# A macaron block with gated delta attention: q0 split in two, the transposes of one tile given to the DMA queue, and FFN weights staged in the homes of wp and wg

## The chip, the cores and the metric

The kernel runs on all 8 cores of one Trainium2 chip. Each core computes one element of the batch (8192 tokens of 1024 channels), and no core needs anything of another. The metric is the device time of the slowest core in microseconds (us), the median of several runs.

## The reference

One layer, three residual steps, each on the layer norm of its input (the reference in short, with its own names):

```
x = x + 0.5 * ffn(layernorm(x))
x = x + attn(layernorm(x))
x = x + 0.5 * ffn(layernorm(x))

ffn(h)  = h @ W.T + b + h @ (up_aux @ lora_up @ lora_down @ down_aux).T
attn(h): q, k, v = short_conv(h @ Wq.T), short_conv(h @ Wk.T), short_conv(h @ Wv.T)   # 4 taps
         beta = sigmoid(h @ Wbeta.T),  gk = -exp(A_log) * softplus(h @ Wgk.T + dt_bias)
         q, k = l2norm(q), l2norm(k);  g = silu(h @ Wgate.T)
         per token:  S = S * exp(gk);  S = S + beta * k (v - k S);  o = q S / 8
         return (rmsnorm(o) * g) @ Wproj.T
```

There are 16 query heads, 4 key and value heads, and a head has 64 channels.

## The kernel before, in words

**Tiles and periods.** The 8192 tokens of a core are 64 tiles of 128 (`NT`, `TL`). The program runs over periods `p` from -2 to 67, and in each period five tiles are in work at different stages: `n1 = p+1` is in the first FFN, `a = p` in the projections of attention, `q = p-1` in the chunk's triangular solve, `s = p-2` in the recurrence of the state, and `w = p-3` in the output projection and the second FFN. Each engine has its own program, written out by hand in this order; semaphores tie them together, and an instruction that waits holds all that stands behind it on its engine.

**TensorE** runs in a period: the small products with `wbg` (L511), `kv`, the first step of the solve `p_e0` (L400), `q0`, then steps of the solve (`p_level`), of the state (`s_values`, `s_state`, `s_second`) and of the output projection (`wp0`, `wp1`), the convolutions (L335, L352) from shifted copies `tapA`/`tapB`, `q1`, the first FFN of the next tile (`f10`, `f11`), the gates `g0`, `g1`, the second FFN (`f20`, `f21`), `p_wk` (L436) and `p_kq` (L446), eight transposes of the next tile's normalised input `hb2` (L361, kind `t2`), and `p_first` (L378 to L392), which opens the solve of the next period. The large products go through three banks of PSUM (`D`, `ND` = 3) in turn, so that each group waits until the third one before it has been read out. `DENSE` lists the groups.

**The other engines.** VectorE adds products to the residual tile `xr` (L669) and takes statistics (L674, L782), updates the solve (L687), forms `U` (L693), the state (L700, L703), `tg` (L708), `og` (L789) and the masked scores `attn` (L716), and copies the transposes of `t2` out of PSUM into `hT2` (L802). `p_first` writes the PSUM that `attn` reads, so it waits for `attn`. ScalarE normalises (L817, one per tile and layer norm), copies raw projections out, and computes `EE`, `nWk` (L920) and the sigmoids. GpSimd computes the reciprocal deviations (L951 to L955), adds the bias to `xr` (L960) and does elementwise work of the solve (`Dm`, `bm`, `DbS`). SyncE issues all transfers of the periods from one queue: `hT1` and `hT3` by transposing DMAs (L1085, L1116), the taps (L1073, L1075), the output (L1094) and the next `x` (L1104).

**The start.** Ahead of the periods the low rank product is added to the FFN's weights: eight blocks of `ffn_WT` (512 KB each) are loaded one behind the other into the six `xr` buffers (L1056, L1057), TensorE forms the low rank part of a block in two halves (L304), and VectorE adds them into `wf` (L651). Meanwhile GpSimd's queue has loaded `wbg`, `wkv`, `wq`, `wg` and `wp` with a cast from float32 to bfloat16. Only when `wf` is complete are the `x` tiles loaded into the `xr` buffers (L1063); before any period starts, TensorE, ScalarE and GpSimd wait until the constants have landed and `dg` is made (`s_init`).

## Time and profile before

| | us |
|---|---|
| median of 3 runs (2128.8 to 2130.53) | 2130.43 |
| the profiled execution | 2134.38 |
| its span, slowest core (core 4) | 2132.8 |
| spans of the 8 cores | 2119.6 to 2132.8 |
| TensorE busy | 1919.1 (90%) |
| TensorE's weight loads | 1347.1 (63%) |
| VectorE busy | 1396.4 (65%) |
| ScalarE busy | 1134.4 (53%) |
| GpSimd busy | 1475.8 (69%) |
| DMA queue of SyncE, share of 16 engines | 30.6% |

The profile is of one execution, with times from the start of the span. "Idle before" is the time for which an engine stood still ahead of an instruction, with what ended it. A matmul's end is modelled: consecutive ones overlap, so that a group's starts, not its ends, tell how long it holds TensorE. A few matmul records are missing; where eight matmuls of 512 columns stand as "x7", one is not recorded.

### The profile page before, as it was taken

The numbers are of one execution on the slowest core, as the hardware profiler recorded it, in microseconds if no ns is written. First come the engines' busy times: TensorE is split into PE (matmuls) and PEld (weight loads), VectorE is DVE, ScalarE is ACT, GpSimd is POOL, SyncE is SP. The second block draws the span as 40 slices with busy tenths as digits, with TensorE's granted clock in tenths as the row PEclk, the third lists the DMA queues.
The fourth block names the chain that finished last, engine by engine and source line by source line (L and its number), as shares of the span: only waits on it lengthen the run. The fifth ranks groups of instructions, "written<-read, shape, count | busy, mean of one in ns | idle before, by whom it ended". The sixth has DMA issues, their size and how long they took to land.

```text
span 2132.8 us, 85272 instructions; the slowest of 8 cores (2119.6 to 2132.8 us)
## 1 busy us (share of the span) xinstructions
PE 1919.1 (90%) x31130; PEld 1347.1 (63%) x31380; DVE 1396.4 (65%) x2907; ACT 1134.4 (53%) x2178; POOL 1475.8 (69%) x2124
## 2 busy tenths in 40 slices
PE   1278999999999999999999999999999999999985
PEld 0166666666666666666666666666666666666652
DVE  1235767677677767676777677666777776667653
ACT  0045555555555555655555555555555555565541
POOL 1146777777777777777777777777777777777753
PEclk9989999999999999999999999999999999999997
DMA  9512223433332333333323332333243333323311
GB/s 173 137 36 47 72 68 91 87 66 78 92 82 66 83 92 82 65 84 87 78 66 92 87 75 70 92 83 74 75 92 82 65 83 92 82 63 86 82 42 45
DMA packets 224183, 170.40 MB, mean 80 GB/s; under 512 B 152714, under 2 KB 203018, under 8 KB 223776
## 3 DMA queue, kind: packets, MB, share of 16 engines
q1 hardware_dynamic: 218208, 157.27, 30.6%
q0 software_dynamic: 5568, 7.67, 2.5%
q8 instruction: 261, 4.28, 0.9%
q14 instruction: 146, 1.20, 0.2%
HBM read 53.95 MB, written 33.55 MB: 41 GB/s over the span
## 4 chain that ended last, share of the span: by engine, by line
PE 59%; DVE 13%; issue 9%; DVEq 5%; DMA 5%; ACT 3%; ACTq 2%; SPq 2%; POOLq 1%; POOL 1%
PE D L326 20%; PE D L318 19%; DVE xr L669 3%; DMA xr<-ffn_WT 3%; PE PP L411 3%; DVEq L673 2%; PE D L335 2%; DVE st L674 2%; DVEq L661 2%; ACTq L838 2%; DVE gr L681 2%; DVE Sbd L700 2%; DVE st L782 2%; PE O L468 1%; PE PP L415 1%
## 5 line engine op out<-in xcount | busy, mean ns | idle before, releaser
L318 PE MATMUL D<-wf,hT 128*128 128x512 bf16 x1861 | 450.5, 384 | 46.0 <-DMA hT<-hb 27.5
L669 DVE TENSOR_TENSOR xr<-xr,D 128x512 f32<-128x512 f32 x384 | 262.1, 683 | 227.1 <-PE D L318 226.6
L817 ACT ACTIVATE hb<-xr,rs 128x1024 bf16<-128x1024 f32 x192 | 236.7, 1233 | 223.9 <-POOL rs L955 223.9
L318 PEld LDWEIGHTS D<-wf,hT 128*128 128x128 bf16 x2048 | 184.0, 98 | 236.4 <-issue 51.5
L960 POOL TENSOR_TENSOR xr<-xr,biasb 128x1024 f32<-128x1024 f32 x128 | 301.4, 2355 | 6.3 <-ACT hb L817 6.1
L326 PE MATMUL D<-hT,wq 128*128 128x128 bf16 x4096 | 256.7, 222 | 0.0
L326 PE MATMUL D<-hT,wg 128*128 128x128 bf16 x4096 | 254.2, 221 | 0.0
L852 ACT ACTIVATE EE<-PP 128x512 bf16<-128x512 f32 x256 | 152.8, 597 | 179.2 <-PE PP L415 157.3
L326 PEld LDWEIGHTS D<-hT,wg 128*128 128x128 bf16 x4096 | 232.3, 99 | 19.4 <-issue 12.9
L326 PEld LDWEIGHTS D<-hT,wq 128*128 128x128 bf16 x4096 | 240.6, 99 | 4.2
L318 PE MATMUL D<-wp,og 128*128 128x512 bf16 x961 | 230.7, 382 | 3.5 <-ACT EE L852 0.2
L967 POOL TENSOR_TENSOR gate<-gr,sg 128x512 bf16<-128x512 f32 x128 | 162.6, 1271 | 97.9 <-ACT sg L841 97.9
L744 DVE SCALAR_TENSOR_TENSOR zs<-z,zl 128x4 f32<-128x4 f32 x64 | 121.5, 1898 | 150.8 <-ACT zl L876 150.8
L951 POOL TENSOR_SCALAR rs<-mv 128x1 f32<-128x1 f32 x192 | 42.9, 223 | 221.2 <-DVE mv L663 215.7
L674 DVE BATCH_NORM_STATS2 st<-xr 128x6 f32<-128x512 f32 x256 | 177.8, 694 | 24.5 <-issue 0.4
L823 ACT ACTIVATE raw<-D 128x512 bf16<-128x512 f32 x192 | 113.3, 590 | 133.7 <-PE D L326 133.7
L318 PEld LDWEIGHTS D<-wp,og 128*128 128x128 bf16 x1024 | 95.1, 98 | 106.7 <-issue 14.2
L687 DVE TENSOR_TENSOR St<-PP,St 128x256 bf16<-128x256 f32 x256 | 105.0, 410 | 69.9 <-PE PP L426 69.5
L1017 POOL TENSOR_TENSOR qt<-qc,EG 128x512 bf16<-128x512 bf16 x128 | 146.3, 1164 | 0.0
L830 ACT ACTIVATE qc<-D 128x512 bf16<-128x512 f32 x128 | 76.2, 595 | 124.3 <-PE D L335 124.1
L953 POOL TENSOR_TENSOR rs<-rs,cst_s 128x1 f32<-128x1 f32 x192 | 109.0, 568 | 29.9 <-issue 2.5
L326 PE MATMUL D<-hT,wkv 128*128 128x128 bf16 x2048 | 126.2, 220 | 0.0
(153 smaller groups left out, 4223.8 us busy)
## 6 DMA issues: line engine op xcount, KB each, us to landing
xr<-x SPq DMA_DIRECT2D x64, 512.0 KB, 4.4
out<-xr SPq DMA_DIRECT2D x64, 512.0 KB, 3.0
tapA<-raw SPq DMA_DIRECT2D x192, 65.5 KB, 2.0
tapB<-raw SPq DMA_DIRECT2D x192, 65.5 KB, 2.1
tapA<-raw SPq DMA_DIRECT2D x192, 65.4 KB, 2.1
tapB<-raw SPq DMA_DIRECT2D x192, 65.4 KB, 2.1
xr<-ffn_WT SPq DMA_DIRECT2D x8, 512.0 KB, 8.6
wq<-wqT POOLq DMA_DIRECT2D x1, 2048.0 KB, 35.8
```

What stands on the lines that cost most here:

```text
L318: i = e.matmul(out=D[b][:, :], lhsT=act_T[:, cb, :], rhs=w[:, cb * C + nh * 512: cb * C + (nh + 1) * 512], start=(cb == 0), stop=(cb == 7))
L326: i = e.matmul(out=D[b][:, blk * 128:(blk + 1) * 128], lhsT=w[:, cb * width + (first + blk) * 128: cb * width + (first + blk + 1) * 128], ...
L669: e.tensor_tensor(out=half, in0=half, in1=D[b][:, :], op=Alu.add).then_inc(s_dfree[b], 1)
L674: e.bn_stats(out=st[k][:, nh * 6:(nh + 1) * 6], in_=xr[n % XB][:, nh * 512:(nh + 1) * 512])
L744: e.scalar_tensor_tensor(out=zs[:, 0:4], in0=z8[:, 0:4], scalar=0.0, in1=zl[:, 0:4], op0=Alu.max, op1=Alu.add)
L817: e.activation(out=hb[k][:, :], in_=xr[n % XB][:, :], func=Act.Identity, scale=rs[k][:, 1:2], bias=rs[k][:, 2:3]).then_inc(s_hb[k], 1)
L823: e.activation(out=raw[n % 2][:, FIRST[kind]:FIRST[kind] + 4, 3:131], in_=D[b][:, :], func=Act.Copy).then_inc(s_raw[kind], 1)
L852: e.activation(out=EE[k % 2][:, :, :, :], in_=PB[:, :], func=Act.Copy).then_inc(s_EE, 1)
L953: e.tensor_tensor(out=rs[k][:, 1:2], in0=rs[k][:, 0:1], in1=cst[:, 1:2], op=Alu.pow)
L960: e.tensor_tensor(out=xr[n % XB][:, :], in0=xr[n % XB][:, :], in1=biasb[:, :], op=Alu.add).then_inc(s_xb[k], 1)
L967: e.tensor_tensor(out=gate[n % 2][:, nh * 4:(nh + 1) * 4, :], in0=gr[nh][:, :], in1=sg[nh][:, :], op=Alu.mult).then_inc(s_gate, 1)
L1017: i = e.tensor_tensor(out=qt[q % 2][:, p2 * 4:(p2 + 1) * 4, :], in0=qc[q % 2][:, p2 * 4:(p2 + 1) * 4, :], in1=EG[q % 2][:, p2 * 128:(p2 + ...
```

## The change

**In the start.** All eight blocks of `ffn_WT` are asked for at once, each with a semaphore of its own (`ldwf[0..7]`), into `stage` and `stage2`, which are the memory of `wp` and `wg` seen as float32. The first tile of `x` is asked for ahead of them, the second behind them, the tiles 2 to 5 one in each of the periods -1 to 2. GpSimd asks for `wbg` and `wkv` when the fourth block has landed, for `wq` in two halves when the eighth has, for `wg` when `wf` is complete, and for `wp` in period 0. The statistics of tile 0 stand ahead of the low rank products on VectorE, and `dg` is made in period -1, behind tile 1's statistics; the waits for `s_init` are moved to the first convolution. The bias has its own semaphores (`ldb`, `s_bias`).

**In every period.** (1) `t2` is gone: the eight transposes on TensorE and the copy on VectorE give way to a transposing DMA from SyncE's queue into one of two buffers `hTa`, and the bank rotation has 14 groups instead of 15. (2) `q0` is cut in two halves of 16 matmuls, with `p_e0` between them. (3) On ScalarE `nWk` stands ahead of the normalisation of `hb2`. (4) On SyncE the taps of `q0` stand ahead of the output store.

```diff
-                 ("f11", 1), ("cq1", 0), ("g0", 0), ("f20", -3), ("g1", 0), ("t2", 1), ("f21", -3)]
+                 ("f11", 1), ("cq1", 0), ("g0", 0), ("f20", -3), ("g1", 0), ("f21", -3)]
...
                     feature_major("kv", a, wkv, 512, 0)
+                if live(a):
+                    b = open_group("q0", a)
+                    feature_blocks(b, range(0, 2), a, wq, C, 0)
                 if live(q):
                     p_e0(q)
                 if live(a):
-                    feature_major("q0", a, wq, C, 0)
+                    feature_blocks(b, range(2, 4), a, wq, C, 0).then_inc(s_dfull[b], 1)
...
-                if live(n1):
-                    e.wait_ge(s_hb["2"], upto(n1))
-                    transposes(n1)
...
         def dve_program(e):
+            e.wait_ge(ldx[0], 16)
+            for nh in range(2):
+                e.bn_stats(out=st["1"][:, nh * 6:(nh + 1) * 6], in_=xr[0][:, nh * 512:(nh + 1) * 512])
...
-                e.wait_ge(ldwf, 16 * (cb + 1))
+                e.wait_ge(ldwf[cb], 16)
...
-                if live(n1):
-                    b = bank_of("t2", n1)
-                    e.wait_ge(s_dfull[b], nth("t2", n1) + 1)
-                    e.tensor_copy(out=hT["2"][:, :, :], in_=Db[b][:, :]).then_inc(s_hT["2"], 1)
...
         def gp_program(e):
+                if p == -2:
+                    e.wait_ge(ldwf[3], 16)
+                    weights("wbgT", wbg, ldkv, 8, 0, 8)
+                    weights("wkvT", wkv, ldkv, 512, 0, 512)
+                    e.wait_ge(ldwf[7], 16)
+                    weights("wqT", wq, ldq, C, 0, 512)
+                    weights("wqT", wq, ldq, C, 512, 512)
+                    e.wait_ge(s_wf, 16)
+                    weights("wgT", wg, ldg, C, 0, C)
+                if p == 0:
+                    weights("wpT", wp, ldp, C, 0, C)
...
         def sp_program(e):
-                if cb >= XB:
-                    e.wait_ge(s_wf, 2 * (cb - XB + 1))
-                if cb >= 1:
-                    e.wait_ge(ldwf, 16 * cb)
-                e.dma_start(out=xr[cb % XB][:, :], in_=dr["ffn_WT"][cb * 128:(cb + 1) * 128, :]).then_inc(ldwf, 16)
+                st_ = (stage if cb < 4 else stage2)[:, (cb % 4) * C:(cb % 4 + 1) * C]
+                e.dma_start(out=st_, in_=dr["ffn_WT"][cb * 128:(cb + 1) * 128, :]).then_inc(ldwf[cb], 16)
...
+                if live(n1):
+                    e.wait_ge(s_hb["2"], n1 + 1)
+                    if n1 >= 2:
+                        b = bank_of("g1", n1 - 2)
+                        e.wait_ge(s_dfull[b], nth("g1", n1 - 2) + 1)
+                    e.dma_start_transpose(out=hTa[n1 % 2][:, :, :], in_=hb["2"][:, :]).then_inc(s_hT["2"], 16)
```

On TensorE, from `p_kq` to `p_first` at the end of one period and on to `q0` in the next, before (`D<-wf,hT` is the second FFN, `SB<-wbg` opens the period):

```order
L318 MATMUL D<-wf,hT 128x512 x8
L446 MATMUL PP<-qc,kvc 64x256 x8
L326 MATMUL D<-hT,wg 128x128 x32
L361 MATMUL D<-ident_s,hb 128x128 x8
L378 MATMUL PP<-kvc 64x64 x8
...
L318 MATMUL D<-wf,hT 128x512 x8
L511 MATMUL SB<-wbg,hT 128x8 x8
L326 MATMUL D<-hT,wkv 128x128 x32
L400 MATMUL PP<-id_s,EE 64x64 x8
L326 MATMUL D<-hT,wq 128x128 x32
```

And the same place now:

```order
L322 MATMUL D<-wf,hT 128x512 x8
L446 MATMUL PP<-qc,kvc 64x256 x8
L333 MATMUL D<-hTa,wg 128x128 x32
L378 MATMUL PP<-kvc 64x64 x8
...
L322 MATMUL D<-wf,hT 128x512 x8
L511 MATMUL SB<-wbg,hTa 128x8 x8
L333 MATMUL D<-hTa,wkv 128x128 x32
L333 MATMUL D<-hTa,wq 128x128 x16
L400 MATMUL PP<-id_s,EE 64x64 x8
L333 MATMUL D<-hTa,wq 128x128 x16
```

The transposes are gone, and `p_e0` (L400) has half of `q0` ahead of it. On ScalarE, between the row sums of the state's step (`cc`) and the first sigmoid (`sg`), before:

```order
L915 ACTIVATE cc<-lnv 128x128 [waits s_cb]
L817 ACTIVATE hb<-xr,rs 128x1024 [waits s_rs2,s_hT2]
L920 ACTIVATE nWk<-PP 128x2x2x64 [waits s_wk]
L837 ACTIVATE sg<-gr 128x512 [waits s_gate,s_gr]
L839 ACTIVATE sg<-sg,cst_s 128x512
```

And now:

```order
L922 ACTIVATE cc<-lnv 128x128 [waits s_cb]
L925 ACTIVATE nWk<-PP 128x2x2x64 [waits s_wk]
L824 ACTIVATE hb<-xr,rs 128x1024 [waits s_rs2,s_hT2]
L844 ACTIVATE sg<-gr 128x512 [waits s_gate,s_gr]
L846 ACTIVATE sg<-sg,cst_s 128x512
```

`nWk` and the normalisation have changed places. On SyncE's queue, from the second tap group of a period to the first of the next, now (before, the output stood ahead of the four taps that wait for `s_rawq0`, and the row with `hTa` was not there):

```order
L1094 DMA tapA<-raw 64x524 [waits s_dfull1,s_rawq0]
L1096 DMA tapA<-raw 64x523
L1094 DMA tapB<-raw 64x524
L1096 DMA tapB<-raw 64x523
L1120 DMA out<-xr 128x1024 [waits s_x3]
L1125 DMA xr<-x 128x1024 [waits stored4]
L1094 DMA tapA<-raw 64x524 [waits s_dfull1,s_rawq1]
...
L1139 DMA_TRANSPOSE hT<-hb 128x8x128 [waits s_hb3,s_dfull2]
L1145 DMA_TRANSPOSE hTa<-hb 128x8x128 [waits s_hb2,s_dfull1]
L1106 DMA_TRANSPOSE hT<-hb 128x8x128 [waits s_hb1,s_dfull2]
```

The load of `x`, which waits until the store has landed, now follows the store at once, shortly ahead of `q1`'s taps.

## Rows read from the trace of the kernel before

**Rows 1.** First 130 us: start, duration, engine, line, operation, count [idle before]
```profile
15.94 1.28 DVE L651 SCALAR_TENSOR_TENSOR wf<-xr,D 128x512 bf16<-128x512 f32 x2 [0.98 <-PE D L304]
16.77 1.18 PE L304 MATMUL D<-og,qt 50*128 50x512 bf16 x2 [0.52 <-DVE wf L651]
...
86.83 6.23 PE L318 MATMUL D<-wf,hT 128*128 128x512 bf16 x16 [17.37 <-DMA hT<-hb]
...
96.73 1.24 ACT L817 ACTIVATE hb<-xr,rs 128x1024 bf16<-128x1024 f32 x1 [13.83 <-POOL rs L955]
...
100.39 0.36 PE L511 MATMUL SB<-wbg,hT 128*128 128x8 bf16 x8 [1.16 <-DVE hT L802]
```

**Rows 2.** Waits in the first 100 us: us in total, times, longest
```profile
DVE wf L651 <- DMA xr<-ffn_WT: 47.6, 7, 7.8
```

**Rows 3.** Stretches: length, busy us (count) per engine, granted clock, DMA share, GB/s
```profile
78.00:82.00 4.00, 0.00 (x0) 0.00 (x0) 0.96 (x3) 0.34 (x1) 1.08 (x3) 1.00 1.02 396
1000.00:1100.00 100.00, 96.30 (x1625) 68.03 (x1635) 72.73 (x151) 56.26 (x109) 75.25 (x111) 1.00 0.34 89
```

**Rows 4.** DMA issues of the whole run: count, size, us to landing
```profile
wkv<-wkvT POOLq DMA_DIRECT2D x1, 1024.0 KB, 20.5
```

**Rows 5.** The matmuls that open a period: duration, first and last start
```profile
L511 PE MATMUL SB<-wbg,hT x512: 166/166/170, 100.4 to 2036.2; 128*128 128x8 bf16 x171
```

**Rows 6.** TensorE in one steady period, in order of time
```profile
1017.12 1.67 PE L318 MATMUL D<-wf,hT 128*128 128x512 bf16 x7 [0.16 <-issue]
1019.27 0.41 PE L446 MATMUL PP<-qc,kvc 64*64 64x256 bf16 x8 [0.47 <-ACT nWk L920]
...
1021.41 0.61 PE L361 MATMUL D<-ident_s,hb 128*128 128x128 bf16 x8
1021.95 0.26 PE L378 MATMUL PP<-kvc 64*64 64x64 bf16 x8
...
1024.79 1.95 PE L326 MATMUL D<-hT,wkv 128*128 128x128 bf16 x32
1026.97 0.31 PE L400 MATMUL PP<-id_s,EE 64*64 64x64 bf16 x8 [0.23 <-DVE EE L737]
...
1032.36 0.25 PE L476 MATMUL SB<-U,Kd 64*64 64x64 bf16 x4
```

**Rows 7.** Waits of TensorE from 400 to 1600 us: total, times, longest
```profile
PE PP L446 <- ACT nWk L920: 16.4, 39, 0.5
PE PP L400 <- DVE EE L737: 11.0, 39, 0.6
...
PE D L335 <- DMA tapB<-raw: 2.2, 4, 0.8
```

**Rows 8.** VectorE in the same period
```profile
1010.75 0.69 DVE L669 TENSOR_TENSOR xr<-xr,D 128x512 f32<-128x512 f32 x1 [2.09 <-PE D L318]
...
1019.80 1.42 DVE L716 TENSOR_TENSOR attn<-PP,Dm 128x256 bf16<-128x256 f32 x4
...
1029.03 2.33 DVE L744 SCALAR_TENSOR_TENSOR zs<-z,zl 128x4 f32<-128x4 f32 x1 [2.32 <-ACT zl L876]
1031.28 0.15 DVE L746 SCALAR_TENSOR_TENSOR zs<-z,zl 128x4 f32<-128x4 f32 x1
1031.36 0.41 DVE L693 TENSOR_TENSOR U<-SB,bb 64x256 bf16<-64x256 f32 x1
```

**Rows 9.** GpSimd in the same period
```profile
1028.99 2.34 POOL L960 TENSOR_TENSOR xr<-xr,biasb 128x1024 f32<-128x1024 f32 x1
```

**Rows 10.** ScalarE in the same period
```profile
1017.51 1.24 ACT L817 ACTIVATE hb<-xr,rs 128x1024 bf16<-128x1024 f32 x1 [1.61 <-POOL rs L955]
1018.65 0.36 ACT L920 ACTIVATE nWk<-PP 128x256 bf16<-128x256 f32 x1
```

**Rows 11.** The 128 transposing DMAs, of `hT1` and `hT3`
```profile
DMA to landing us min/median/max: 3.0/3.1/4.9
```

**Rows 12.** SyncE's queue, the load of x
```profile
1034.28 0.52 SPq L1104 DMA_DIRECT2D xr<-x  x1
```

More of the change, by code:

```diff
@@ L165, in build_program @@
         hb = {k: sb("hb" + k, [128, C], BF16) for k in "123"}
-        hT = {k: sb("hT" + k, [128, 8, 128], BF16) for k in "123"}
+        hT = {k: sb("hT" + k, [128, 8, 128], BF16) for k in "13"}
+        hTa = [sb(f"hTa{i}", [128, 8, 128], BF16) for i in range(2)]
         st = {k: sb("st" + k, [128, 12], F32) for k in "123"}
@@ L233, in build_program @@
         s_x3 = sem("s_x3")
+        s_set = sem("s_set")
+        s_bias = sem("s_bias")
+        ldb = sem("ldb")
+        ldwf = [sem(f"ldwf{i}") for i in range(8)]
         s_gr = sem("s_gr")
@@ L323, in feature_major, with feature_blocks @@
                 b = open_group(kind, n)
-                for blk in range(4):
+                feature_blocks(b, range(4), n, w, width, first).then_inc(s_dfull[b], 1)
+            def feature_blocks(b, blks, n, w, width, first):
+                for blk in blks:
                     for cb in range(8):
@@ L327, in feature_major @@
                                      lhsT=w[:, cb * width + (first + blk) * 128: cb * width + (first + blk + 1) * 128],
-                                     rhs=hT["2"][:, cb, :], start=(cb == 0), stop=(cb == 7))
-                i.then_inc(s_dfull[b], 1)
+                                     rhs=hTa[n % 2][:, cb, :], start=(cb == 0), stop=(cb == 7))
+                return i
             def conv_channels(b, blks, first):
@@ L355, in conv_kv @@
                                          start=(pair == 0), stop=(pair == 1))
-                i.then_inc(s_dfull[b], 1)
-            def transposes(n):
-                b = open_group("t2", n)
-                for cb in range(8):
-                    i = e.matmul(out=Db[b][:, cb * 128:(cb + 1) * 128], lhsT=hb["2"][:, cb * 128:(cb + 1) * 128],
-                                 rhs=ident[:, :], start=True, stop=True, is_transpose=True)
                 i.then_inc(s_dfull[b], 1)
@@ L510, in pe_program @@
                     for cb in range(8):
-                        i = e.matmul(out=SB[:, 384:392], lhsT=hT["2"][:, cb, :], rhs=wbg[:, cb * 8:(cb + 1) * 8],
+                        i = e.matmul(out=SB[:, 384:392], lhsT=hTa[a % 2][:, cb, :], rhs=wbg[:, cb * 8:(cb + 1) * 8],
                                      start=(cb == 0), stop=(cb == 7))
@@ L778, in dve_program @@
                     s_level(q, 5)
-                if live(m):
+                if live(m) and m > 0:
                     e.wait_ge(ldx[m % XB], 16 * (m // XB + 1))
@@ L939, in gp_program, with weights @@
                 e.dma_start(out=dst, in_=dr[name][:, :]).then_inc(ldlora, 16)
-            e.dma_start(out=wbg[:, :].rearrange("p (b w) -> p b w", b=8),
-                        in_=dr["wbgT"].rearrange("(b p) w -> p b w", p=128)).then_inc(ldkv, 16)
-            for name, t_sb, sm in [("wkvT", wkv, ldkv), ("wqT", wq, ldq), ("wgT", wg, ldg), ("wpT", wp, ldp)]:
-                e.dma_start(out=t_sb[:, :].rearrange("p (b w) -> p b w", b=8),
-                            in_=dr[name].rearrange("(b p) w -> p b w", p=128)).then_inc(sm, 16)
-            e.wait_ge(ldm, 16 * NLDM)
-            e.wait_ge(s_init, 1)
+            def weights(name, t_sb, sm, width, first, count):
+                e.dma_start(out=t_sb[:, :].rearrange("p (b w) -> p b w", b=8)[:, :, first:first + count],
+                            in_=dr[name].rearrange("(b p) w -> p b w", p=128)[:, :, first:first + count]).then_inc(
+                                sm, 16)
+            e.wait_ge(s_set, 1)
             def rstd(k, n):
@@ L985, in gp_program @@
                 if live(n1):
+                    if n1 == 0:
+                        e.wait_ge(s_bias, 1)
                     add_bias("1", n1)
```

78 lines of the change are left out of this document (46 added, 32 removed).

## The prediction

> **What bounds the kernel now.** I read the stretches first. In a steady 100 us TensorE is busy for 96.30 us, VectorE for 72.73, GpSimd for 75.25, the DMA engines for about a third, all at a granted clock of 1.00 (2.4 GHz) [rows 3]. So a steady period lasts as long as TensorE's own work and its few waits, and a gain must take away a group of matmuls or a wait in front of one. The opening matmuls of the 64 periods run from 100.4 to 2036.2 us [rows 5], 30.7 us a period on average; the remaining 96.6 us are the tail. That leaves 100.4 us of start, 4.7% of the span, in which TensorE has nearly nothing to do. The waits of that stretch name the cause: VectorE stands for 47.6 us waiting for blocks of `ffn_WT` [rows 2], one at a time. The start is a chain of transfers, the periods a chain of TensorE with gaps. I price the two apart.
>
> **The start.** Now every block is on its way from the beginning, so I ask how fast the chain goes without the load. VectorE's first pair of sums starts at 15.94; the product for the next block starts 0.83 us later, at 16.77 [rows 1]. Half of the 1.18 us of that pair brings the next sum, with a hand-off of about 0.1: 0.83 + 0.59 + 0.1 = 1.5 us a block. The eighth pair would thus start at 15.94 + 7 x 1.5 = 26.4 and end at 27.7. Ahead of it come two delays: tile 0's statistics stand on VectorE before the low rank copies, while one bias multiplication has gone, an estimate of +1 us from two passes over 512 columns at the 0.69 us that such a pass takes [rows 8], less one; and the last two constants that open VectorE's program are asked for behind two FFN blocks, an estimate of +1. `wf` is complete at about 30 us. Is the load itself faster? At 78 to 82 us plain loads of `x` move at 396 GB/s on this core while the other cores load too [rows 3]; 4.2 MB of FFN weights and 1 MB of `x` take 13 us at that rate, and land by about 18. At half that rate they would land by 31 and hold the chain by 2 or 3 us, which I keep for the range.
>
> What was behind `wf` is no longer behind it: the `x` load, its statistics, normalisation and transposing of tile 0 lie beside the sums. The first FFN therefore starts at about 30.2 instead of 86.83. From there to the first period took 100.39 - 86.83 = 13.56 us [rows 1]. In it the last step, from the end of the normalisation (96.73 + 1.24 = 97.97) to the opening matmul, was 2.4 us through TensorE and VectorE; through the DMA it is the issue, 3.1 us to landing [rows 11] and hand-offs, 3.9 us: +1.5. The first period opens at 30.2 + 13.6 + 1.5 = 45.3, a gain of **55 us**. The casting loads must keep up: `wkv` took 20.5 us while four others and the FFN weights shared the engines [rows 4], and is now asked for at about 14, so by 35 at the worst and needed at 45. `wq` follows, needed 2 us later; `wg` is needed some 18 us into the period. `dg` is 3.4 us of VectorE beside the new transfer. Bounds for the start: 48 us (loads at half rate, or `wq` late) to 60.
>
> **The period, part by part.** (1) The transposes hold TensorE from 1021.41 to 1021.95 [rows 6]: -0.54 us. VectorE's copy of 0.7 us stood behind `attn`, off this path. (2) `nWk` first. ScalarE was idle for 1.61 us before the normalisation [rows 10] and `nWk` needs 0.36, so it fits into idle time and delays nothing. TensorE's wait for it is 16.4 / 39 = 0.42 us a period [rows 7], to which comes the overlap of 0.17 that two back-to-back groups have (a 512-column matmul is recorded as 0.38 us but they start every 0.21): -0.6 us. (3) `q0` split. The wait for `EE` is 11.0 / 39 = 0.28 [rows 7], with the overlap 0.4. Half of `q0` is 0.98 us, more than that: -0.4 us. (4) The store behind `q0`'s taps: at nothing, TensorE waits for taps in 4 periods of 39 [rows 7].
>
> The sum is 1.54 us, but not all of it can be had. **What is late next is `attn`.** VectorE starts at 1010.75, released by TensorE's `f10`, and from there works without a pause over 0.2 us until `attn` ends at 1019.80 + 1.42 = 1021.22 [rows 8]. `p_first` starts at 1021.95 [rows 6], 0.73 us later. Parts 1 and 2 would bring it forward by 1.14, through those 0.73. None of VectorE's work in that stretch goes, so `p_first` waits about 0.5 us, and of 1.14 only about 0.65 stays. Part 3 lies on the other side of `p_first` and keeps 0.4. Second comes `U`: VectorE's `zs` takes 2.33 us where its twin takes 0.15, and ends when GpSimd's bias addition ends (1028.99 + 2.34 = 1031.33) [rows 8, 9]. `U` ends at 1031.77, TensorE wants it at 1032.36 [rows 6, 8], and would come 1.05 us earlier. GpSimd's chain starts from `p_first` and ScalarE's sigmoid, and moves by 0.4 to 0.65: a wait of 0 to 0.1, and as much again at the state behind it. I take **0.9 us a period**, 57 us over 63 periods, and 1 us for the tail, in which TensorE waits for other things. Bounds: 0.5 a period (32 us), if `U` and the state fall back by the smaller shift and part 3 is lost; 1.2 (76 us), if the waits with their overlaps are bigger than I take them.
>
> The new transfer itself. `hb2` ends at 1018.75 [rows 10], SyncE and the DMA engines are idle there, and 3.1 us after the issue it lands, at about 1022.0, at the longest seen 1023.8 [rows 11]. The period's opening would be wanted at about 1023.9 (0.2 us ahead of `kv` at 1024.79, less 0.65): just in time even then. The Trainium skill, "VectorE: DVE Perf Modes", section "The three transpose paths", gives 1309 ns for a 128x128 block by the DMA and 390 ns by TensorE, and its rules prefer TensorE. Eight blocks one after another would be 10.5 us by the page, an estimate, and the opening would come over 5 us late in each period. The trace disagrees: all 128 transfers of just this size landed within 4.9 us [rows 11].
>
> **Sum.** 55 + 57 + 1 = 113 us. The profiled execution was 2134.38 us, 1.6 more than its span and 4 more than the median; against the median of 2130.43 the changed kernel takes about **2017 us**.
>
> **Rivals.** *A, the steady gain is smaller.* The waits for `U` and the state take what part 3 gives: 0.5 us a period, 2130.4 - 55 - 32 - 1 = 2042. For it: GpSimd is as full as VectorE and its chain moves least. Against: 0.6 us of slack at `U`. *B, all three parts stay*, 1.5 us a period: 2130 - 56 - 94 = 1980. It needs `attn` earlier than VectorE's row of work allows; almost only against. *C, the taps of `q1` collide.* The load of `x` was issued at 1034.28 [rows 12]; behind the store's landing it moves some 2.7 us later, into the taps of `q1`. If these land 0.5 us later than TensorE wants them in each period, 2017 + 32 = 2049. For it: the waits for `tapB` in rows 7 show a slack that is sometimes gone. *D, the start gives less*, `wg`, `wq` or tile 0 late: 2025 to 2035. *E, slower.* The transposing of `hb2` meets other traffic and lands late. The opening waits from a landing of about 5 us on, and every microsecond beyond it costs 63. The other gains are eaten up from 5 + 113/63 = 6.8 us on; at twice the longest landing of rows 11, 9.8 us, it is 2017 + 4.8 x 63 = 2319. Against it stand the idle engines in that stretch and the maximum of 4.9. By the skill's price of a block, as above, it would be about 2360. That the change does not do what it says (loads serial in spite of one issue) would take back nearly all of the start's 55 us and belongs to D: 2017 + 48 = 2065.
>
> **Chances.** The forecast (2000 to 2030) 0.55, A 0.18, B 0.06, C 0.10, D 0.08, E and a serial load 0.03. The range, 1996 to 2043, takes the forecast, A, D and the bounds 60 + 76 and 48 + 40 of the two parts. A measurement can tell 0.2% (4 us) from no change. Faster 0.97, within 0.2% 0.01, slower 0.02.
>
> **What would show it.** Right: the first opening at 43 to 48 us, and VectorE no longer waiting for FFN blocks; a steady period of about 29.6 us in place of 30.5; no wait of TensorE for `nWk` or for `EE` at L400, but one of some 0.5 us before `p_first`, ended by VectorE's `attn`. Wrong: a wait of the opening for the DMA of `hTa`, waits at the first convolution or at `q1`'s for taps, or an opening later than 50 us. If `p_first` does not wait, VectorE's row of work is not what I take it for, and B is nearer.

## The result, and the profile after

| | before | after |
|---|---|---|
| median of the runs | 2130.48 us | 2081.43 us |
| ratio (95% interval) | | 0.9767 (0.9748 to 0.9786) |
| span of the profiled execution | 2132.8 us | 2077.3 us |
| first opening of a period | 100.4 us | 71.4 us |
| step from opening to opening, periods 8 to 57: median (mean) | 30.54 (30.71) us | 30.00 (30.18) us |
| step from period 1 to period 2 | 34.9 us | 44.6 us |
| tail behind the last opening | 96.7 us | 97.5 us |

The changed kernel is 49 us faster; 113 us was forecast, and 2081 lies far above the range. Of the 55.5 us between the spans, 29.0 come from the start, 27.3 from the periods, and the tail takes 0.8. The periods' part is not even: the 60 steps behind the first three give 33.7 us, 0.56 each, and the first three together lose 6.4, because one of them is 9.6 us longer. (Executions in which one die ran at a lower clock are left out of ratios, profiles and steps here and below, but not of the medians, which they raise by at most 2.2 us; where they were half of a run's executions, single ones are given.)

Start of the changed kernel, in the columns of [rows 1]:

```profile
14.85 0.20 ACT L818 ACTIVATE bgrow_s<-bgrow_s 128x4 f32<-128x4 f32 x1 [12.51 <-DMA cw_s<-cw]
...
22.48 1.29 DVE L661 SCALAR_TENSOR_TENSOR wf<-wp,D 128x512 bf16<-128x512 f32 x2 [0.98 <-PE D L310]
22.84 4.34 SPq L1106 DMA_TRANSPOSE hT<-hb  x1
...
24.00 1.29 DVE L661 SCALAR_TENSOR_TENSOR wf<-wp,D 128x512 bf16<-128x512 f32 x2 [0.24 <-PE D L310]
...
33.54 1.29 DVE L661 SCALAR_TENSOR_TENSOR wf<-wg,D 128x512 bf16<-128x512 f32 x2 [0.23 <-PE D L310]
35.37 0.88 POOL L948 DMA_DIRECT2D wg<-wgT  x1 [8.67 <-DVE wf L661]
...
39.35 5.98 PE L322 MATMUL D<-wf,hT 128*128 128x512 bf16 x16 [5.31 <-DMA hT<-hb]
...
47.50 0.23 POOL L957 TENSOR_SCALAR rs<-mv 128x1 f32<-128x1 f32 x1 [8.88 <-DVE mv L673]
...
65.31 0.57 POOL L959 TENSOR_TENSOR rs<-rs,cst_s 128x1 f32<-128x1 f32 x1 [17.58 <-issue]
...
67.78 1.22 SPq L1145 DMA_TRANSPOSE hTa<-hb  x1
...
71.36 0.36 PE L511 MATMUL SB<-wbg,hTa 128*128 128x8 bf16 x8 [26.04 <-DMA hTa<-hb]
```

VectorE no longer waits for FFN blocks: its pairs of sums follow each other every 1.52 us, as priced, with one pause of 0.4 us. But three other waits have come: for the last constant (14.85), for a transposing DMA that took 16.3 us from issue to landing (asked at 22.84, used at 39.35), and one of 17.58 us between two operations of GpSimd with one value each. The row's end, "issue", names nothing; `wg`, asked for at 35.37, took 29.6 us to land, at 64.95, and the second operation starts 0.36 us behind that. The transposing of `hTa`, asked for only then (67.78), took 3.2 us.

TensorE's waits from 400 to 1600 us (compare [rows 7]): those for `nWk` and `EE` are gone, as forecast, and others have come.

```profile
PE PP L378 <- DVE attn L726: 11.6, 28, 0.5
PE SB L476 <- issue: 8.3, 37, 0.4
PE D L342 <- DMA tapB<-raw: 6.8, 10, 2.2
PE PP L378 <- issue: 2.2, 9, 0.3
```

Period 1 stands still in a way that no steady period does. First GpSimd, then TensorE:

```profile
96.97 1.00 POOL L948 DMA_DIRECT2D wp<-wpT  x1 [0.17 <-issue]
...
114.92 0.67 POOL L984 TENSOR_TENSOR DbS<-bm,Dm 128x256 f32<-128x256 f32 x1 [15.67 <-issue]
...
116.37 0.42 PE L400 MATMUL PP<-id_s,EE 64*64 64x64 bf16 x8 [16.23 <-DVE EE L747]
```

In that stretch the transposing of `hb1` took 16.9 us. The DMA view of 107 to 112 us counts per queue packets, MB and share of 16 engines (q0 is GpSimd's cast load, q1 holds SyncE's transfers); under it the same view of a steady 3 us with one transposing and nothing else:

```profile
q0 software_dynamic: 399, 0.82, 94.4%
q1 hardware_dynamic: 397, 0.10, 15.4%
```

```profile
DMA packets 1056, 0.26 MB, mean 87 GB/s; under 512 B 1056, under 2 KB 1056, under 8 KB 1056
...
q1 hardware_dynamic: 1056, 0.26, 45.9%
...
hTa<-hb SPq DMA_TRANSPOSE x1, 3.1
```

Both queues move as many packets, 399 and 397, but a packet of the cast load has 2 KB and one of the transposing 256 bytes. So beside such a load a transposing gets about 80 packets/us, and the thousand that it consists of would take about 13 us (an estimate, 1056 / 80); alone they passed in under 2. By the Trainium skill, "DMA: Bandwidth & Descriptors", section "Queues, rings and completion order", each engine changes between the queues with work at packet boundaries; the equal counts agree.

### The profile page after: what moved, and what is told of

Read it like the earlier page. It is cut to its first block, busy times and chain, and to the rows that moved or that the text cites. A ratio compares the mean times of both kernels' runs of the same rounds, so it can differ in the third digit from the quotient of the medians.

```text
span 2077.3 us, 84360 instructions; the slowest of 8 cores (2065.5 to 2077.3 us)
## 1 busy us (share of the span) xinstructions
PE 1909.1 (92%) x30868; PEld 1314.5 (63%) x30868; DVE 1361.0 (66%) x2843; ACT 1140.5 (55%) x2178; POOL 1477.0 (71%) x2125
## 4 chain that ended last, share of the span: by engine, by line
PE 55%; DVE 15%; issue 12%; DVEq 5%; DMA 4%; SPq 3%; ACT 3%; POOL 1%; POOLq 1%; ACTq 1%
PE D L322 20%; PE D L333 18%; DVEq L683 3%; DVE attn L726 2%; PE D L342 2%; DVE xr L679 2%; PE PP L411 2%; DVE st L684 2%; DMA tapB<-raw 2%; DVEq L671 2%; DVE og L804 2%; DVE gr L691 1%; DVE Sbd L710 1%; PE O L468 1%; DVE st L792 1%
## 5 line engine op out<-in xcount | busy, mean ns | idle before, releaser
L322 PE MATMUL D<-wf,hT 128*128 128x512 bf16 x2048 | 492.8, 384 | 14.7 <-DMA hT<-hb 14.7
L322 PEld LDWEIGHTS D<-wf,hT 128*128 128x128 bf16 x2048 | 184.1, 98 | 224.3 <-issue 39.8
L333 PE MATMUL D<-hTa,wq 128*128 128x128 bf16 x4096 | 263.5, 220 | 0.0
L333 PE MATMUL D<-hTa,wg 128*128 128x128 bf16 x4096 | 253.9, 221 | 0.0
L333 PEld LDWEIGHTS D<-hTa,wg 128*128 128x128 bf16 x4096 | 232.0, 99 | 19.3 <-issue 12.9
L322 PE MATMUL D<-wp,og 128*128 128x512 bf16 x1024 | 243.3, 381 | 0.0
L333 PEld LDWEIGHTS D<-hTa,wq 128*128 128x128 bf16 x4096 | 239.8, 99 | 4.1
L754 DVE SCALAR_TENSOR_TENSOR zs<-z,zl 128x4 f32<-128x4 f32 x64 | 132.2, 2065 | 157.0 <-ACT zl L883 157.0
L333 PE MATMUL D<-hTa,wkv 128*128 128x128 bf16 x2048 | 127.5, 221 | 0.0
```

Source lines behind the costliest of these rows:

```text
L322: i = e.matmul(out=D[b][:, :], lhsT=act_T[:, cb, :], rhs=w[:, cb * C + nh * 512: cb * C + (nh + 1) * 512], start=(cb == 0), stop=(cb == 7))
L333: i = e.matmul(out=D[b][:, blk * 128:(blk + 1) * 128], lhsT=w[:, cb * width + (first + blk) * 128: cb * width + (first + blk + 1) * 128], ...
L754: e.scalar_tensor_tensor(out=zs[:, 0:4], in0=z8[:, 0:4], scalar=0.0, in1=zl[:, 0:4], op0=Alu.max, op1=Alu.add)
```

## The experiments

A "step" is the median from opening to opening in periods 8 to 57 of the profiled execution. Waits are TensorE's from 400 to 1600 us: total us, times, longest. The changed kernel has 2081.43 us and a step of 30.00.

### The start: what holds the opening

**a_sem.** In GpSimd's program up to period 2 semaphores take the place of drains; `q0` also waits for both halves of `wq`.

```diff
-                e.tensor_scalar(out=rs[k][:, 0:1], ...)
-                e.drain()
+                e.tensor_scalar(out=rs[k][:, 0:1], ...).then_inc(s_gd, 1)
+                e.wait_ge(s_gd, made)
```

> The changed kernel with the 'drain' instructions of GpSimd's program replaced, in periods -2 to 2, by a wait on a semaphore that the instruction ahead increments (and the wait for wq taken for both halves). Theory: a drain on GpSimd also waits until the transfers that GpSimd itself asked for have landed (wg landed at 64.95 us and the next instruction started at 65.31; wp landed at 114.7). Then the first opening comes at 54 us in place of 71.4, the step from period 1 to period 2 takes about 35 us in place of 44.6, and the whole 2055 us (2050 to 2060). Rival: GpSimd is held by the work of asking for a transfer of 2 MB (writing its descriptors), or by the load on the DMA engines; then semaphores change nothing and it stays at 2081.

2079.1 us, ratio 0.9739 (0.9717 to 0.9761): hardly faster, where 2050 to 2060 was expected: a miss. The waits on GpSimd are gone, and `hTa(0)` is asked for at 54.1 instead of 67.8. It then takes 16.1 us:

```profile
48.42 0.57 POOL L970 TENSOR_TENSOR rs<-rs,cst_s 128x1 f32<-128x1 f32 x1
...
70.52 0.35 PE L512 MATMUL SB<-wbg,hTa 128*128 128x8 bf16 x8 [24.65 <-DMA hTa<-hb]
```

The step from period 1 to 2 falls from 44.6 to 40.0. So either of two causes is enough to hold the opening until `wg` has landed: in the changed kernel the wait on GpSimd (the transposing behind it took 3.2 us), here the slow transposing.

**a_wlate.** a_sem (up to period 3), and `wg` is asked for only when `hTa(0)` and `hT1(1)` have landed, `wp` in period 1 behind the `gk` block.

```diff
+                if p == 0:
+                    e.wait_ge(s_wf, 16)
+                    e.wait_ge(s_hT["2"], 16)
+                    e.wait_ge(s_hT["1"], 32)
+                    weights("wgT", wg, ldg, C, 0, C)
...
+                    if a == 1:
+                        weights("wpT", wp, ldp, C, 0, C)
```

> The changed kernel, its GpSimd drains up to period 3 replaced by semaphores, and the two late weight loads moved out of the way of the transposing DMAs: wg is asked for only when hTa(0) and hT1(1) have landed, wp in period 1 behind the gk block. Theory (both causes act: a drain on GpSimd lasts as long as a load that GpSimd asked for is in flight, and a transposing DMA shares the engines packet by packet with such a load): with wg out of the way the transposing of hTa(0), asked at 54.1 in the run with semaphores, lands about 3.1 us later, opening at 57 to 58 us instead of 70.5; the step from period 1 to 2 at 34 to 36 us instead of 40.0; wg, asked near 60, lands near 78, so period 0 may become 1 to 3 us longer (25.8 before). Whole time about 2062. Rival (the transposing is slow in the opening for another reason, as cold queues or the other loads): opening stays at 68 to 71 and the time at 2079 or above.

2068.1 us, ratio 0.9695 (0.9675 to 0.9715), 6 us over the theory's 2062. The opening stands at 55.0, even a little before the theory's 57 (`hTa(0)` was asked for at 48.1, and took 6.5 us beside the rest of `wq`), and the step from period 1 to 2 is 36.4. Period 0 pays more than expected, 32.7 us instead of 24.4: now `kv`'s taps meet `wg`'s load.

```profile
55.00 0.35 PE L512 MATMUL SB<-wbg,hTa 128*128 128x8 bf16 x8 [11.90 <-DMA hTa<-hb]
...
69.80 0.28 PE L343 MATMUL D<-tapA,dg 128*64 128x128 bf16 x1 [9.52 <-DMA tapB<-raw]
```

**a_wldrain.** a_wlate with every drain back:

```diff
-                if period[0] <= 3:
+                if period[0] <= -3:
```

> The run with late wg and wp, but with all of GpSimd's drains back as in the changed kernel. It separates the two causes. Theory (each acts by itself: a drain on GpSimd lasts until GpSimd's own loads have landed): the statistics of tile 0's second norm stand at 47 us while wq's second half is in flight until 53.8, so the drain holds rs until about 54 (a wait of 6 to 7 us at the drain between the first and the second operation of rs), hb2 at 56, hTa landed near 60, opening 59 to 62 us instead of 55.0; in period 1 the drain in front of DbS waits again for nothing or for wp, asked at the gk block, where the next drain stands behind it. Whole time 2070 to 2076. Rival (the drains cost nothing by themselves, only the shared engines do): opening at 55 to 56, whole time as with semaphores, 2068.

2070.6 us in the profiled execution (the others spread too far for a verdict: ratio 0.9782, 0.9689 to 0.9875), opening at 56.0. The time is the theory's, the opening the rival's. GpSimd in this run:

```profile
49.76 0.76 POOL L970 TENSOR_TENSOR rs<-rs,cst_s 128x1 f32<-128x1 f32 x1 [3.99 <-issue]
...
57.60 0.99 POOL L949 DMA_DIRECT2D wg<-wgT  x1 [5.17 <-DMA hT<-hb]
...
76.05 0.19 POOL L1016 CAST gkh<-gkf 128x4 bf16<-128x4 f32 x1 [13.61 <-issue]
```

Here nothing of SyncE's is late, and the drain still waits: 3.99 us, until `wq`'s second half had landed (49.4 here, 53.8 in a_wlate, which made the opening 3 to 6 us earlier than the theory had it), and 13.61 us, until 0.17 us behind `wg`'s landing at 75.88. With semaphores in the same places (a_wlate) these operations follow each other within 0.2 us while the same loads are in flight. So a drain does wait for the loads. But here this costs little: the first wait is made up for by a transposing that now has no load beside it (3.3 us instead of 6.5), and in the second TensorE stands for `kv`'s taps anyway.

The four openings show the two edits apart. With `wg` asked for early the opening is at 71.4 with drains and 70.5 with semaphores, with `wg` late at 56.0 and 55.0. The semaphores are worth 1 us either way, the late load some 15, as it takes the load from beside both the drain and the transposing.

**a_start.** a_wlate with `ident` and `cw` asked for ahead of `x` and the FFN blocks, and the eight small constants behind the first transposing.

```diff
-            for name, t_sb in [("bgrow", bgrow), ("rms2", rms), ("cst", cst)]:
+            for name, t_sb in [("bgrow", bgrow), ("rms2", rms), ("cst", cst), ("ident", ident), ("cw", cw)]:
...
                     e.dma_start_transpose(out=hT["1"]...)
+                if p == -1: (load id2, triI, triA, maskI, maskN, sel2, gath, spread)
```

> The run with late wg and wp, with ident and cw asked ahead of x and the FFN blocks, and the eight small constants behind the first transposing DMA. Theory (the head of the changed kernel waits for cw, landed behind two FFN blocks: s_set at 15.2 us instead of 9.0, and hT1(0) is asked when the load of wkv is already in flight, so its transposing takes 16.3 us): s_set near 10, hT1(0) asked near 17 to 18 and landed by 25, the weight sum done near 33 (its pace of 1.52 us per block holds) and f10 begins there instead of 39.4; opening 50 to 53 us instead of 57 to 58; whole time 5 to 6 us under the run without it. Rival (the loads of wkv and wq set the opening: wq's second half landed at 56.05): opening moves by less than 2 us, period 0 waits for wq instead.

2063.7 us, ratio 0.9687 (0.9671 to 0.9703), no difference from a_wlate that the intervals allow. The sums begin 5 us sooner (21.66 in a_wlate) and `f10` starts at 31.93 instead of 38.09, but the opening stays at 55.1: the transposing of `hTa(0)`, asked for at 42.98, takes 11.8 us beside `wq`'s second half (landed 54.6). The rival had the place.

```profile
16.68 1.28 DVE L662 SCALAR_TENSOR_TENSOR wf<-wp,D 128x512 bf16<-128x512 f32 x2 [0.98 <-PE D L311]
...
31.93 6.03 PE L323 MATMUL D<-wf,hT 128*128 128x512 bf16 x16 [3.69 <-DMA hT<-hb]
...
55.13 0.36 PE L512 MATMUL SB<-wbg,hTa 128*128 128x8 bf16 x8 [17.17 <-DMA hTa<-hb]
```

### The period: what each edit is worth

**b_nwk.** The kernel before with `nWk` ahead of the normalisation, nothing else.

```diff
+                    e.activation(out=nWk[q % 2]...)
                 if live(n1):
                     normalize("2", n1)
-                    e.activation(out=nWk[q % 2]...)
```

> The kernel before with one part alone, nWk ahead of the normalisation of hb2 on ScalarE. By the prediction's pricing, all of the wait and its overlap goes: 0.6 us a period, steady period 29.9 in place of 30.54, the whole 2092. By the theory that a hand-off from VectorE to TensorE costs about 0.36 us after the end of VectorE's instruction (read in the changed kernel at L378 and L476), attn is late after 0.73 - 0.36 = 0.37 us: steady period 30.15, a wait of some 0.2 us at L378 for attn, the whole 2106.

2112.0 us, ratio 0.9897 (0.988 to 0.9915), step 30.29. Both missed: the edit is worth 0.25, and no wait for `attn` came (0.8 us in 39 periods), while the one for `EE` grew from 0.28 to 0.42 us a period. **a_nwkold** is the other way about, the changed kernel with these two in the order of before:

```diff
-                    e.activation(out=nWk[q % 2]...)
                 if live(n1):
                     normalize("2", n1)
+                    e.activation(out=nWk[q % 2]...)
```

> The changed kernel with ScalarE's order of before in one place: normalize of the second norm ahead of the negated copy nWk. Theory (either part alone, the removed transposes or the early nWk, already brings p_first to the point where attn is late, so the two are not added up: 0.25 for nWk alone, 0.22 for both without the split): L446 waits for nWk again, 0.4 to 0.6 in a period, the wait of L378 for attn goes, and the steady period stays at 30.00 to 30.10; whole time 2081 to 2087. Rival (they add up, as forecast): the steady period at 30.25 to 30.6, whole time 2096 to 2118.

2095.9 us, ratio 0.9831 (0.9816 to 0.9847), step 30.24, at the lower end of what the rival had. **a_q0whole**: the changed kernel with all 32 matmuls of `q0` behind `p_e0` again.

```diff
-                    b = open_group("q0", a)
-                    feature_blocks(b, range(0, 2), a, wq, C, 0)
...
-                    feature_blocks(b, range(2, 4), a, wq, C, 0).then_inc(s_dfull[b], 1)
+                    feature_major("q0", a, wq, C, 0)
```

> The changed kernel with q0 in one piece again, behind p_e0, all else kept. Theory: the gain of the split is lost again one third of a period later, where TensorE now waits for U (behind VectorE's zs, which ends with GpSimd's bias addition); so without the split the wait for EE at L400 comes back (0.4 us a period with the overlap) and the wait for U goes: steady period 30.0 to 30.1 us in place of 30.00, the whole within 8 us of 2081. Rival: the split is worth its 0.4 us and something else takes it: then the period is 30.4 and the whole 2107.

2103.0 us, ratio 0.9854 (0.9833 to 0.9875), step 30.32: the split is worth 0.32, three times the theory's bound and near the rival's 0.4. **a_t2only** has the edits of a_q0whole and a_nwkold together, so that of the period's edits only the removed transposes and the store's place are left.

> The changed kernel with nWk again behind the normalisation and q0 again in one piece: of the four edits of the period only the transposes given to the DMA (and the store's place) are left. Theory (the early nWk is worth 0.24 with or without the rest and the split 0.32, which leaves nearly nothing of 0.54 for the removed transposes: TensorE reaches the wait for nWk no earlier, and what it saves behind it ends in front of the matmuls of EE): steady period 30.5 to 30.65, the wait of L400 for EE at 0.45 to 0.8 a period in place of 0.28, L446 still waiting about 0.4 for nWk; whole time 2110 to 2120. Rival (the transposes are worth their 0.54 and the three terms are not additive): steady period 30.0 to 30.2, whole time 2082 to 2095.

Two executions took 2113.6 and 2114.6 us, the step is 30.52 against 30.54 before, as the theory had it. As a table, with waits in us per period (the total of the stretch over its 39.1 to 39.8 periods; in the rows with "transposes out" the store has its new place too):

| kernel | step | L446 for `nWk` | L400 for `EE` | L378 for `attn` | L476 for `U` or unnamed |
|---|---|---|---|---|---|
| before | 30.54 | 0.42 | 0.28 | 0 | 0 |
| transposes out (a_t2only) | 30.52 | 0.37 | 0.56 | 0 | 0 |
| `nWk` first (b_nwk) | 30.29 | 0 | 0.42 | 0 | 0 |
| transposes out, `nWk` first (a_q0whole) | 30.32 | 0 | 0.45 | 0.29 | 0 |
| transposes out, split (a_nwkold) | 30.24 | 0.36 | 0 | 0 | 0.33 |
| all (after) | 30.00 | 0 | 0 | 0.29 | 0.22 |

The early `nWk` is worth 0.20 to 0.25 in each pair of rows, the split 0.28 to 0.32, and the removed transposes with the store's new place nothing: the step changes by -0.02 alone and by +0.03 on top of `nWk`. From a_t2only:

```profile
PE PP L400 <- DVE EE L744: 21.9, 37, 0.7
PE PP L446 <- ACT nWk L924: 14.6, 34, 0.7
```

**a_attn.** The statistics of tile `m` (L792) moved behind `attn` on VectorE.

```diff
+                    attn_of(q, 1)
+                if live(m) and m > 0: (wait for x, two bn_stats, stats("1", m))
```

> The changed kernel with the statistics of tile m (two BN_STATS and the aggregate) moved behind attn on VectorE. Theory (p_first now waits for attn, which stands behind gates and statistics on VectorE): the wait of L378 for attn, 11.6 us in 400 to 1600, goes, p_first starts 0.3 us earlier; but the solve chain behind it follows it only in part, as in the run where the negated copy alone went first, so the steady period falls by 0.1 to 0.3, to 29.7 to 29.9, and the time to 2062 to 2075. Rival (the period is set by the chain state to bias to zs and attn's wait is slack): the L378 wait goes, the L476 wait grows by as much, period 29.95 to 30.05, time 2079 to 2084.

2102.4 us, ratio 0.9866 (0.985 to 0.9882), step 30.41: the wait of L378 goes, as both said, but the kernel becomes 21 us slower than without the edit, worse than the rival's 2079 to 2084. The statistics now stand between `attn` and what follows it on VectorE: in the medians of the periods `DbS` and `EE` end 0.54 us later behind the opening than in the changed kernel, and `U` 0.53:

```profile
PE SB L476 <- DVE U L703: 19.3, 34, 0.6
PE D L342 <- DMA tapB<-raw: 13.5, 14, 2.0
...
PE PP L400 <- DVE EE L747: 5.9, 15, 0.6
```

**a_bias.** GpSimd's bias addition moved behind the `gk` block, so that it no longer runs beside `zs`.

```diff
-                if live(n1): (wait for s_bias) add_bias("1", n1)
                 if live(a):
                     e.wait_ge(s_zs, upto(a))
...
                     e.tensor_tensor(out=Rl[:, :, :], ...)
+                if live(n1): (wait for s_bias) add_bias("1", n1)
```

> The changed kernel with GpSimd's bias addition for the next tile (2.35 us) moved behind the gk block (gkf, gkh, gkl, Rh, Rl) in its program. Theory: VectorE's zs is held for as long as the bias addition runs beside it; moved, zs takes 0.15 to 0.2 us in place of 2.07, U is ready 1.5 us or more earlier, the wait at L476 goes and the 0.4 us of the split arrive: steady period 29.65 us, the whole about 2059. Rival: zs waits for something else (scalarE's chain) or the bias, late now, holds f10 and the state: period 30.0 or longer, the whole 2081 to 2095.

2084.7 us, ratio 0.9763 (0.974 to 0.9786): the rival's time, but by neither of its reasons. `zs` takes 0.16 us instead of 2.07 on average, the wait of L476 is gone, and the shortest step is 29.65; the median stays at 30.03, since L342 now waits for taps:

```profile
PE D L342 <- DMA tapB<-raw: 22.3, 21, 2.4
```

In one period its taps of `q1` were asked for from 1038.33 on, 1.0 us behind the load of `x` (1037.30), and landed as late as 1044.01 (a tap group alone lands 1.5 us behind its issue). **a_biassp** is a_bias with the output stored ahead of `q0`'s taps, as before the change:

```diff
                     taps("kv", a)
+                if live(w - 1): (wait for s_x3) store xr to out
...
                     taps("q0", a)
-                if live(w - 1): (wait for s_x3) store xr to out
```

> The changed kernel with the bias addition behind the gk block, as in the earlier run, and SP's store of the output back ahead of q0's taps. Theory (the gain of the bias edit was lost to q1's taps, asked 1.0 us behind the load of x, which the store's later place pushed from 1034.3 to 1037.3): x load 3 us earlier again, taps of q1 land in 1.5 to 2.6 us, the wait of L342 for tapB under 3 us in 400 to 1600 (22.3 with the bias edit alone), steady period at 29.65 to 29.75, whole time 2060 to 2066. Rival (the store is not the cause, q1's taps are slow since they are asked while the x load runs in either order, as before): the wait for tapB stays above 15 us, the period at 29.95 or more, whole time 2078 to 2085.

Two executions took 2065.9 and 2064.0 us, the step is 29.71, as the theory had it.

```profile
PE D L342 <- DMA tapB<-raw: 5.4, 11, 1.3
```

**a_spold.** The same edit of the store alone, without the one of the bias.

> The changed kernel with the output stored ahead of q0's taps, and nothing else. Theory (the store's later place costs by q1's taps only, and TensorE's wait for tapB is 6.8 us in 400 to 1600, 0.17 a period): that wait falls to below 2.5 us, the mean of the steady periods by 0.1 to 0.15, the median hardly; whole time 2072 to 2080. Rival (the store ahead of the taps delays q0's taps instead, or the gain turns into the wait for U): the mean period falls by less than 0.05, whole time 2080 to 2084.

2096.0 us, ratio 0.9836 (0.9821 to 0.985): 14.5 us slower than the changed kernel, where both theories said no slower. The wait for taps fell, as said, but another one came, in 13 periods and up to 1.5 us long, whose releaser the profile does not name:

```profile
PE D L342 <- issue: 12.0, 13, 1.5
...
PE D L342 <- DMA tapB<-raw: 2.3, 5, 1.1
```

In 11 of the 13 it stands in the middle of `q0`'s convolution, between matmuls that no semaphore parts, and `q0`'s taps had landed some 4 us before it ended. One of them, and the DMA view of 917.0 to 918.2 us of this run (packets, MB, share of 16 engines):

```profile
919.50 0.24 PE L342 MATMUL D<-tapB,dg 128*64 128x128 bf16 x1 [1.44 <-issue]
```

```profile
q8 instruction: 1, 0.02, 4.9%
```

That packet of 16 KB is a block of instructions, and it ended 1.4 us before TensorE went on. The same holds throughout. Of TensorE's waits over 0.25 us from 400 to 1600 us in front of an instruction without a semaphore there are 4 before the change, 3 after, 15 in a_spold, 2 in a_biassp and 10 in a_best1, and all 34 ended 1.3 to 1.6 us behind the end of such a packet. In 33 of them a load of `x` was in flight when the packet began, though such a load is in flight for only some 4 us of a period. So TensorE waits there for its own instructions, which come late beside the load of `x`. This is read from the packets' records; no run has tested it. So the store's new place, which I priced at nothing, is worth 14.5 us in the changed kernel, and costs about 20 together with the bias edit (a_bias against a_biassp): the two must be chosen together.

### Combinations

**a_best1** is a_start with the bias addition and the store as in a_biassp.

> Combination: early constants, semaphores up to period 3, late wg and wp, bias addition behind the gk block, output stored ahead of q0's taps. Theory (the terms of the single runs add up: opening 55, period 1 near 36, steady period 29.7 as in the run with bias and store): 2042 to 2048 us. Rival (with the bias addition behind the gk block a wait takes part back in the first periods or with the x load): 2050 to 2062.

2045.7 us, ratio 0.959 (0.9568 to 0.9613), step 29.79, as the theory had it. **a_best2** adds the edit of a_attn.

> The same combination and the statistics of tile m behind attn on VectorE, the edit that lengthened the period to 30.41 by itself. Theory (there the late statistics pushed U and zs, which had no slack; with the bias addition behind the gk block that chain has 2 us to spare): the wait of L378 for attn goes, none of L476 for U comes, steady period 29.3 to 29.55, whole time 2025 to 2038. Rival (U, or the solve chain before L400, is late all the same): L476 or L400 waits by 0.3 or more, steady period 29.65 to 30.2, whole time 2042 to 2075.

2037.9 us, ratio 0.956 (0.9543 to 0.9577), the fastest of all, 43 us under the changed kernel. The time is the theory's (2025 to 2038), the step of 29.70 lies in the rival's range (29.65 to 30.2). The edit that cost 21 us alone now gives some 8, though the two intervals just overlap: `U` has room here. Of the two waits named, that for `U` stays away, and L400's has come, at 0.13 us a period less than half of the rival's 0.3:

```profile
PE D L343 <- DMA tapB<-raw: 9.1, 15, 1.5
PE PP L401 <- DVE EE L748: 5.1, 13, 0.5
```

## Why the prediction was wrong

**The direction and the places held.** Faster, no wait of VectorE for FFN blocks, no wait for `nWk` or `EE`, a new one in front of `p_first` ended by `attn`; the steady transposing lands in 3.1 us (maximum 4.0). The Trainium skill, "VectorE: DVE Perf Modes", section "The three transpose paths", has 1309 ns for one block by the DMA, for eight one after another 10.5 us, an estimate. Here eight blocks in one transfer took 3.1. Both large terms were too big.

**The start: 55 forecast, 29 measured, and 9.6 lost in period 1.** The steps, with what they cost:
- `wf` complete at 30: it was 34.8. The pace held, the two "+1" delays did not: the sums began at 22.48, not near 18. The constants behind two FFN blocks landed late, and a_start, with them ahead, began at 16.68. The product's inputs, last of GpSimd's first queue, landed late too (TensorE's first product at 13.97).
- The transposing of tile 0 "lies beside the sums": it took 16.3 us, as `wkv` and `wq` were in flight. With the first point, `f10` started at 39.35 instead of 30.2: 9.2 us.
- From `f10` to the opening 13.56 + 1.5: it was 32.0, 16.9 us more. The 13.56 was read from a stretch of the kernel before in which no cast load was in flight any more. **This is the step that failed most**: I asked whether each load would arrive before its reader ("must keep up", bounded at 48), not what the loads do to others while in flight. Two mechanisms follow, each able to hold the opening alone: GpSimd's drain (the changed kernel, where it holds the request for `hTa` until 67.78) and the packets shared with a transposing (a_sem). Only asking for `wg` later moved the opening, from 71.4 to 55.0, or to 56.0 with the drains kept.
- Moving `wp` into period 0 was listed, not priced. It is the same pair of causes again: 9.6 us.

Rival D had the place ("late"), at 2025 to 2035; it was mis-sized in the same way.

How much the late loads can give back is bounded, as they must pass at some time: a_wlate gains 16.4 us at the opening and 8.2 in the step from period 1, and pays 8.3 in period 0.

**The period: 0.9 forecast, 0.54 measured.** The starts of TensorE's groups behind the opening (medians of periods 8 to 57) say where. From `g0` to L446 the step became 0.54 shorter, where 0.6 was priced for `nWk`. From the opening to the solve's step behind L400 it became 0.30 shorter, where 0.4 was priced for the split. From `g1` to `p_first`, where the transposes were, it became only 0.05 shorter (0.36 less for the transposes gone, nearly all of it spent on a wait for `attn`). And it grew by 0.26 from the solve's step behind L400 to L476, and by 0.11 from L476 to the convolution of `q1`. The waits agree: new are 0.29 for `attn`, 0.21 at L476 and 0.11 more for taps.

The term that failed is the first: **0.54 for the transposes**, worth nothing by itself. Two things were wrong in it. Its size: in a_t2only `p_first` starts 1.97 us behind `g1`, before 2.33, so TensorE saved 0.36. And its path: I let the opening and all behind it follow, with GpSimd's chain starting "from `p_first`". It does not. Before the change:

```profile
1013.95 0.68 DVE L669 TENSOR_TENSOR xr<-xr,D 128x512 f32<-128x512 f32 x1
...
1018.92 0.62 ACT L837 ACTIVATE sg<-gr 128x512 f32<-128x512 f32 x1
...
1021.23 1.28 POOL L967 TENSOR_TENSOR gate<-gr,sg 128x512 bf16<-128x512 f32 x1 [1.37 <-ACT sg L841]
...
1025.52 0.67 POOL L978 TENSOR_TENSOR DbS<-bm,Dm 128x256 f32<-128x256 f32 x1
```

VectorE reads out `f11` (1013.95) and takes statistics, GpSimd makes the deviation, ScalarE normalises `hb2` (1017.51), copies `nWk`, and goes on without a pause to the sigmoid (1018.92); that releases GpSimd's gate (1021.23), from which GpSimd works without a pause over 0.2 us to `DbS`, and `EE` and L400 (1026.97) follow. From the read-out to L400 this takes 13.02 us here, and in the median of the periods 13.03 before and 13.02 in a_t2only. The transposes lie on none of it. The only link that starts from `p_first` is VectorE's `bb`, four columns wide. In a_t2only it starts 0.36 us earlier ahead of L400 than before, but takes longer, and in both its end lies within 0.03 us of that of GpSimd's `Dm`, which runs beside it. Count and shortest, median and longest duration in ns from 400 to 1600 us, before and in a_t2only:

```profile
L727 DVE TENSOR_TENSOR bb<-beta,rk x39: 163/307/603, 408.4 to 1576.3; 128x4 f32<-128x4 f32 x39
```

```profile
L734 DVE TENSOR_TENSOR bb<-beta,rk x39: 161/681/689, 422.3 to 1587.2; 128x4 f32<-128x4 f32 x39
```

So L400 keeps its place in the chain, 2.75 us behind the opening instead of 2.38, and the time that the opening has gained is waited for in front of it.

The chain also says why the early `nWk` is worth less than the wait in front of L446. TensorE's wait of 0.42 for it did go, but the period fell by only 0.20 to 0.25. That is what ScalarE saves: with `nWk` ahead, in idle time, the sigmoid follows the normalisation at once. In b_nwk:

```profile
1033.99 1.24 ACT L817 ACTIVATE hb<-xr,rs 128x1024 bf16<-128x1024 f32 x1 [0.43 <-POOL rs L955]
1035.14 0.61 ACT L837 ACTIVATE sg<-gr 128x512 f32<-128x512 f32 x1
...
1037.45 1.27 POOL L967 TENSOR_TENSOR gate<-gr,sg 128x512 bf16<-128x512 f32 x1 [1.10 <-ACT sg L841]
```

The way from the read-out of `f11` to L400 is 12.77 us in b_nwk and 12.76 in a_q0whole, 0.26 shorter, while the gate stands 5.73 to 5.75 us ahead of L400 in all four kernels in which L400 waits for `EE`. The split takes L400 out of this chain: behind it L400 waits for nothing.

Second, the slack at `U` of 0.6 us does not hold: between the end of `U` and L476 lie 0.36 us of hand-off (`U` ends at 1053.47 + 0.41 = 1053.88, L476 starts at 1054.24, and the medians of 35 periods say the same), so that 0.2 was there, not 0.6. This is the wait that rival A had. That its 0.5 a period comes near the 0.54 measured is luck: it let the waits take what the split gives, and the split kept 0.28 to 0.32; what went was the term of the transposes. With the bias addition out of the way (a_bias) the wait was gone. Third, rival C, the taps of `q1`: 0.17 a period here, less than half its price, and 0.56 as soon as TensorE comes earlier (a_bias).

The store at nothing was a wrong step too, in the other direction: a_spold.

## What to carry to other kernels

Ask of every transfer that is moved not only whether it lands before its reader, but what is in flight beside it and what its issuer does meanwhile: a transfer of small packets, or a drain on the engine that asked for a large load, can last until that load has landed. When removing work on the busiest engine, find for each wait behind it the chain of other engines that ends it, and follow it back to where it leaves the busiest engine; a gain that lies behind that point is waited for again, and what shortens the chain counts even where the wait seen elsewhere is larger. And try a pair of edits together where one alone shows nothing or harm: a_bias and a_attn gained nothing or cost 21 us alone, and gave 16 and 8 with their partners.

## What was unexpected of the hardware

- A drain on GpSimd lasts until the cast loads that GpSimd itself asked for have landed: 17.58, 15.67, 13.61 and 3.99 us, each ending 0.2 to 0.4 us behind a landing. With semaphores in the same places the next operation began within 0.2 us (a_sem, a_wlate).
- A transposing DMA of 128x1024 took 3.1 us from issue to landing alone and 16.1 to 16.9 beside cast loads, at equal packet counts of both queues, 399 and 397 in 5 us. Taps asked for beside a cast load were late too: TensorE waited 9.52 us for those of `kv` (a_wlate).
- A VectorE operation on 4 columns took 2.07 us on average beside a GpSimd addition over 1024 columns, its twin directly behind 0.15, and the first 0.16 when the addition was moved (a_bias).
- TensorE stood still in front of matmuls that wait for no semaphore, each time until 1.3 to 1.6 us behind the end of a 16 KB packet of instructions; 33 of 34 such packets began while a load of `x` was in flight.
